# Loading a count table strip by strip, one piece behind each store, in place of one transfer per block

## The edit

Each block of the first pass is loaded in pieces of one strip, `load_strip`, one behind each store from step 400 on, in place of one transfer behind the eighth step after its last strip. The row of real destinations is loaded ahead of a block's first strip. A piece waits for the store of its own strip, eight steps back. The unloop waits for all pieces of its block (`block_in` counts them). The first pass begins at step 428 in place of 440, so that its last piece is issued at step 415 of the build for the unloop at step 420; before, the transfer was issued at step 415 for the unloop at step 432. The second and third pass load whole blocks as before.

```diff
--- before.py
+++ after.py
@@ -75,7 +75,7 @@
 HOTS = 4
 ABUF = 4
 ABLK = 3
-FIRST_AT = 440
+FIRST_AT = 428
 LAST_STEP = FIRST_AT + SPB * (VB + 2) - SPB + 26
 AT_UNLOOP, AT_HOT = (-8, -6), -4
 AT_S0, AT_S1, AT_S2, AT_TOP, AT_REST, AT_MID, AT_LOW = 20, 21, 22, 24, 29, 30, 35
@@ -395,13 +395,13 @@
         real_hot3 = rg[:, 768:768 + 4 * P].bitcast(bf16).rearrange("p (b n) -> p b n", b=4)
         agg_left3 = rg[:, 1280:1280 + 2 * P].rearrange("p (b n) -> p b n", b=2)
 
-        def strips_in(u):
-
-            return min((u + 1) * SPB + ES_TILES, BSLOTS - 1)
-
-        def load_at(u):
-
-            return strips_in(u) + BODY
+        def strip_in(k):
+
+            return min(k + 1 + ES_TILES, BSLOTS - 1)
+
+        def block_in(n):
+
+            return sum(16 * (1 + (VB_COLS[m] // STRIP if m < VB else 1)) for m in range(n % ABLK, n + 1, ABLK))
 
         def dense_at(step, offset):
 
@@ -519,33 +519,44 @@
             sp.dma_start(real_d[:, :], realT).then_inc(st_plan, 16)
 
 
-            def load_block(n):
-
-                u = n % VB
-                k = VB_COLS[u] // STRIP
-                if n < VB:
-                    for t in range(strips_in(u) - BODY + 1, strips_in(u) + 1):
-                        sp.wait_ge(strip_out[t % BODY], 16 * (t // BODY + 2))
+            def load_row(n):
+
                 if n >= ABLK:
                     sp.wait_ge(agg_done, n - ABLK + 1)
                 if n == 2 * VB + ABUF:
                     sp.dma_start(rows_view(5), io["x"].rearrange("(b p) d -> p b d", p=P)).then_inc(ld_x2, 16)
+                u = n % VB
                 sp.dma_start(real_row[:, n % ABLK, :], real_d[u:u + 1, :].broadcast_to([P, P])).then_inc(a_in[n % ABLK], 16)
+
+            def load_strip(k):
+
+                u, i = divmod(k, SPB)
+                if i == 0:
+                    load_row(u)
+                for t in range(strip_in(k) - BODY + 1 if k == 0 else strip_in(k), strip_in(k) + 1):
+                    sp.wait_ge(strip_out[t % BODY], 16 * (t // BODY + 2))
+                sp.dma_start(a_blk[u % ABLK][:, i * STRIP:(i + 1) * STRIP].rearrange("p (o r) k -> p o (r k)", o=1), A_d[:, k:k + 1, :]).then_inc(a_in[u % ABLK], 16)
+
+            def load_block(n):
+
+                u = n % VB
+                k = VB_COLS[u] // STRIP
+                load_row(n)
                 sp.dma_start(a_blk[n % ABLK][:, 0:VB_COLS[u]].rearrange("p (g r) k -> p g (r k)", r=STRIP), A_d[:, u * SPB:u * SPB + k, :]).then_inc(a_in[n % ABLK], 16)
 
             sp.wait_ge(ld_row, 48)
             sp.wait_ge(st_plan, 64)
-            loaded = 0
             for s in range(BSLOTS):
                 b = s % BODY
                 if b == 0:
                     rows = steps_at(mybir.EngineType.SP, 4 * s + 3 * BODY, BODY, A_ROWS - 1)
                 sp.wait_ge(evacuated, BANKS + s + 1)
                 sp.dma_start(A_d[:, bass.ds(rows[b], 1), :], strips[:, b:b + 1, :]).then_inc(strip_out[b], 16)
-                if loaded < VB and s == load_at(loaded):
-                    load_block(loaded)
-                    loaded += 1
-            for n in range(loaded, LAYERS * VB):
+                if 0 <= s - strip_in(0) - BODY < STRIPS:
+                    load_strip(s - strip_in(0) - BODY)
+            for k in range(BSLOTS - strip_in(0) - BODY, STRIPS):
+                load_strip(k)
+            for n in range(VB, LAYERS * VB):
                 load_block(n)
 
             sp.wait_ge(slot_out, SJ)
@@ -956,7 +967,7 @@
 
                 u, b = n % VB, n % ABLK
                 w = VB_COLS[u]
-                dve.wait_ge(a_in[b], 32 * (n // ABLK + 1))
+                dve.wait_ge(a_in[b], block_in(n))
                 if 0 <= u - 1 + j < BLOCKS:
                     at = a_blk[b][:, 0:w, u - 1 + j]
                     return dve.scalar_tensor_tensor(at, real_row[:, b, 0:w], slot_id[:, j:j + 1], at, ALU.not_equal, ALU.mult)
```

## The program it belongs to

```python
h = x @ W_pre + b_pre
loop_mask = (src != dst).astype(h.dtype)[:, None]
for l in range(3):
    msgs = h[src] * loop_mask
    agg = jax.ops.segment_sum(msgs, dst, num_segments=N)
    x_neigh = agg @ W_conv[l] + b_conv[l]
    h = jnp.concatenate([x_neigh, h], axis=-1) @ W_upd[l] + b_upd[l]
    h = jax.nn.relu(h)
# three more layers of other kinds follow; each has a layer norm ahead and a residual sum behind
```

## Baseline

| | |
|---|---|
| time, median of 3 runs | 5709.34 us (5703.62 to 5710.64) |
| profiled execution: time, span | 5705.32 us, 5703.5 us |
| busy in the span: TensorE, VectorE, ScalarE, GpSimd | 87%, 64%, 47%, 32% |
| mean granted TensorE clock | 0.953 of full speed |
| stores of the build | 1184 of 98 KB, issued from 112.0 to 1207.3 us |
| block loads of the three passes | 150 of up to 1568 KB, issued from 386.3 to 2110.0 us |
| HBM traffic | read 511.57 MB, written 134.42 MB |

### Profiler output for the unedited kernel

One profiled execution on the slowest core, in us unless ns is written; L12 is line 12 of the kernel. 1 busy time (PEld: TensorE's weight loads), 2 busy tenths in 40 slices (PEclk: granted clock), 3 DMA queues, 4 the chain that ended last, 5 costly groups with the idle time before them and its releaser, 6 DMA issues.

```text
span 5703.5 us, 104696 instructions
## 1 busy us (share of the span) xinstructions
PE 4958.1 (87%) x27719; PEld 3589.1 (63%) x27720; DVE 3632.5 (64%) x9506; ACT 2707.2 (47%) x7037; POOL 1836.9 (32%) x1948
## 2 busy tenths in 40 slices
PE   5879999999999997888888887688888888899998
PEld 3447777778888884444444444566665565677775
DVE  7987777754433435666666667455555555588886
ACT  4664444421111116767676666322222222488885
POOL 0000000001100004666666665566666666111111
PEclk9999999999999998988888898799999999999999
DMA  4456555655545552222222121333333333233330
GB/s 96 155 165 196 184 191 187 197 181 199 200 170 208 194 176 55 45 46 45 45 46 45 44 46 44 84 87 86 86 87 87 87 87 87 73 119 136 139 127 28
DMA packets 389109, 650.09 MB, mean 114 GB/s; under 512 B 91668, under 2 KB 330222, under 8 KB 363707
## 3 DMA queue, kind: packets, MB, share of 16 engines
q1 hardware_dynamic: 331370, 526.22, 28.0%
q0 software_dynamic: 57424, 120.01, 8.9%
HBM read 511.57 MB, written 134.42 MB: 113 GB/s over the span
## 4 chain that ended last, share of the span: by engine, by line
PE 52%; another core or an unknown queue 13%; DVE 10%; issue 9%; DMA 6%; ACT 5%; DVEq 3%; SPq 1%; POOL 1%; ACTq 0%; POOLq 0%
PE ps L1722 17%; PE ps L1843 12%; PE ps L1981 8%; DMA A_d<-scaled 6%; PE ps L1757 5%; PE ps L1842 2%; PE ps L1644 2%; DVE rg L1041 1%; DVE onehot L828 1%; ACT ps L1526 1%; DVE tabs L1305 1%; DVE planes L1141 1%; DVEq L460 1%; ACT planes L1531 1%
## 5 line engine op out<-in xcount | busy, mean ns | idle before, releaser
L1722 PE MATMUL ps<-planes 128*128 128x384 bf16 (+1 forms) x7350 | 1256.8, 329 | 2.8 <-issue 1.4
L608 POOL DMA_INDIRECT rg<-tab_L,tabs x832 | 803.5, 966 | 1071.0 <-DMA tab_L<-planes 589.1
L1722 PEld LDWEIGHTS ps<-planes 128*128 128x128 f16 (+1 forms) x7350 | 1039.2, 143 | 164.7 <-issue 14.6
L1479 ACT ACTIVATE scaled<-onehot,rg 128x128 f32<-128x128 f32 x2912 | 893.2, 388 | 397.7 <-PE ps L1843 200.6
L1843 PE MATMUL ps<-scaled,rg 128*128 128x512 f32 x1664 | 1029.0, 712 | 0.0
L1842 PEld LDWEIGHTS ps<-rg,onehot 128*128 128x128 f32 x1664 | 345.4, 216 | 745.6 <-issue 441.3
L1423 ACT ACTIVATE scaled<-ps 128x392 f16 x1184 | 539.8, 496 | 521.6 <-PE ps L1757 372.0
L1041 DVE TENSOR_SCALAR rg<-onehot,tabs 128x392 f16<-128x392 f16 x2368 | 624.0, 323 | 204.6 <-PE ps L1757 194.2
L838 DVE TENSOR_TENSOR planes<-planes,ps 128x128 f32 x832 | 239.3, 288 | 569.4 <-remote 470.4
L1981 PE MATMUL ps<-tabs,planes 128*128 128x256 f32 x2450 | 588.1, 392 | 12.7 <-DVE tabs L1305 10.4
L1757 PE MATMUL ps<-rg 128*128 128x392 f16 x2368 | 564.3, 353 | 20.6 <-DVE rg L1041 3.9
(11 more groups left out here) (273 smaller groups left out, 6963.5 us busy)
## 6 DMA issues: line engine op xcount, KB each, us to landing
planes<-A_d SPq DMA_DIRECT2D x196, 1568.0 KB, 8.4
A_d<-scaled SPq DMA_DIRECT2D x1184, 98.0 KB, 1.9
planes<-rows_d SPq DMA_DIRECT2D x209, 256.0 KB
rg<-tab_L,tabs POOLq DMA_INDIRECT x1248
planes<-tab_L,tabs POOLq DMA_INDIRECT x416
real_row<-real_d SPq DMA_DIRECT2D x200, 32.0 KB, 4.7
planes<-w_d SPq DMA_DIRECT2D x209, 9.0 KB
tab_L<-planes SPq DMA_DIRECT2D x7, 476.0 KB, 3.1
```

Source lines behind the costliest of these rows:

```text
L608: pool.indirect_dma_start(ring[:, q * GROUP + g, 0:width], None, table[:, :], bass.IndirectOffsetOnAxis(idxT[:, at:at + 1], 0)).then_inc(g ...
L1479: last = act.activation(scaled[:, s % 4, m * P:(m + 1) * P], onehot[:, q % 2, g, :], ACT.Copy, scale=ring[:, s, D + m:D + m + 1])
L1722: last = pe.matmul(ps_agg(u), a_blk[n % ABLK][:, 0:w, k], q_rows[n // VB % 2][:, k].rearrange("p t n -> p (t n)"), start=(k == 0), stop=(k ...
```

## On the chip

The kernel now needs 1.7% more time.

The change made the kernel slower. Timed beside each other, the changed kernel took 5803.39 us (median of 8 runs, 5789.18 to 5811.41) and the kernel before 5704.44 us (10 runs, 5695.46 to 5720.47): a ratio of 1.0167, with a 95% interval of 1.0154 to 1.018.

What follows compares the result with a forecast made beforehand. TensorE was taken to carry the overlap, interrupted by the block transfer. Terms: 40 (overlap) + 10 (entry) + 3 (earlier start) - 15 (given back) = 38 us saved, so 5671 us, range 5642 to 5702.

Steps and rivals of the forecast that it cites:

- SyncE's term: In the overlap, SyncE issues two transfers a step, close on 0.8 of 1.05 us; within the 15 us given back.
- the late last strip: At the unloop, the last strip is requested only five steps ahead; within the 15 us given back over 48 blocks.
- The block transfer did hold up the stores: In the overlap, the 1568 KB load delays stores, so TensorE waits for ScalarE; removing this gains 40 us.
- the entry: In the build at 380 to 420 us, first loads stall evacuations, losing about 14 us; 10 us counted as recovered.
- The other side: At the unloop, late pieces make VectorE wait over 1.5 us per block, giving back 72 us: 5728 us; slower 0.12.

## Review

### Why the prediction was wrong

The prediction was 5671 us, 38 us less than before; the changed kernel took 5803.39 us, 99 us more than the 5704.44 us beside it.

**Main cause: SyncE's issue rate.** In the stretch where the build of the count table and the first dense pass overlap, the changed kernel has SyncE issue a store and a load in each step, and SyncE can't do that at TensorE's pace. From 700 to 1180 us SyncE went through 402 steps, 1.19 us each. They are made up of 1.00 us for store and load (0.39 us to the load, 0.61 us to the next store: 402 us), 51 register loads of 0.57 us, one for eight steps (29 us), 26 loads of the row of real destinations, one for each block, of about 0.5 us (13 us), and issues that took longer than usual (about 27 us): 471 of 480 us. The rest is waits for a strip's store to land, and the engine waited for no strip. Before, it waited for strips 141.1 us of the same stretch. The build ended 103 us later, and the two profiled executions differ by 92 us in the whole. Four measurements stand behind that cause. With pieces of two and of four strips, so a half and a quarter of the loads, the kernel took 0.994 and 0.9921 of the time before. With as many pieces and an eighth of the bytes it still took 1.0176 of it. And with whole blocks as before and one transfer of 8 KB added in each step, which nobody waits for, it took 1.0295. On how little such an issue is, the Trainium skill, page DMA: Bandwidth & Descriptors, section Issuing engines are not separate DMA queues, says that the time on the sequencer to start a transfer is usually small relative to the transfer itself. By this trace that holds for one transfer (0.43 us of issue, 2.6 us to the landing) and misleads for many: the landings overlap, the issues don't.

**The step that failed** was SyncE's term. The prediction had "two transfers of about 0.33 us a step, so close on 0.8 us of a step of 1.05 us", and counted 15 us back for it and for the late last strip together. The 0.33 us is the issue of a store alone, and twice that is 0.66; what makes it 0.8 isn't said. The loads took 0.43 us, and 0.61 us from their start to the next store's; the register loads, the row and the slow issues were left out: 1.19 us a step measured in place of 0.8. Between pieces of four strips (0.9921 of the time before) and of one (1.0167) lie about 140 us, an estimate from the two ratios; the prediction had 15. With 1.05 us a step to be met, this is not a smaller gain, it is another engine that sets the pace. One half of it could have been read before: SyncE waited for strips 141 us in 450 steps, which is 0.31 us a step to spare. That a further transfer costs 0.61 us was measured in the changed kernel.

**What was right.** The block transfer did hold up the stores, and pieces removed that. In the changed kernel ScalarE's wait for landed stores went from 73.7 to 3.6 us of 480, and TensorE's wait for ScalarE from 23.5 to 0.5 us, but there a late SyncE alone can bring these waits back, as the later start of the pass below shows. The clean reading is with pieces of four strips, where SyncE keeps up: TensorE waited 0.2 us for ScalarE, and the gain was 40 us, by the kernel beside it (5654.32 against 5694.26 us), close to the 38 us forecast for the whole. That near match doesn't confirm each term (see the entry). TensorE's granted clock was then 1.00 from 700 to 1100 us, and the 784 steps from 400 on took 789 us, 1.01 us each.

**The entry**, where the first loads stall the build and the prediction counted 10 us back, did not get better with pieces of one strip: from 380 to 420 us 33 strips were evacuated, against 39 before. From 120 to 320 us a step took 0.65 us, with VectorE busy 197 of 200 us, and SyncE needs over 1 us for a pair. With pieces of four strips it was 41, and two more at 0.65 us are little over 1 us, with dense products already begun; so the 10 us were not seen in this window.

**The other side was named, and priced too low.** The prediction's way to a loss was "the short pieces land late behind SyncE's issues", with VectorE waiting over 1.5 us at each unloop (where it takes the loops out of a block), and 5728 us. VectorE did wait, 3.7 us in each of 26 waits, and starved TensorE (49.8 us for one-hots). But the lateness was priced as a delay at one point of each block, and it grows in every step until something stops it. A later unloop shows that: with the first pass begun four steps later, VectorE's wait fell from 97.2 to 54.0 us, ScalarE's for stores rose from 3.6 to 162.5 us, and the time stayed at 1.0177 of before. And with pieces of four strips VectorE waited 54.7 us too, and the kernel was faster.

**The clock is not the cause.** In the overlap TensorE's granted clock was at its lower level (half) for 116 of 934 us, and before for 34 of 821 us. In the kernel before, twelve matmuls with the count table took 2.11 us at a granted clock of 1.00 and 3.63 us at a mean of 0.56, so the lower level does cost TensorE time. But with the first pass begun four steps later it was granted for only 51 of 919 us, 17 us more than before, and the overlap still took 1.17 us a step, the kernel 1.0177 of the time before. So at most a small part of the loss hangs on the clock: SyncE works all the time at either level, and it sets the pace. How much of the last 17 us of the build (its last store at 1310.8 us, and at 1293.3 us with the later start) is the clock's, no run tells. With pieces of four strips the lower level was granted for only 14 of 789 us.

Left open: what holds an issue for 1 to 2.5 us now and then. It is there with an eighth of the bytes too (about 27 us in 480), so it isn't the bytes of the pieces. And no run issued the pieces from another engine than SyncE, which would take its load away without changing their number.

### What to carry to other kernels

Before splitting a transfer into n pieces, add up what the issuing engine does in one period, from the start-to-start times of its own timeline and with its register loads and waits, and compare that with the period of the engine that sets the pace; time that the issuer spends waiting for work is all that there is to spend. Cut only until the burst no longer blocks the queue: 16 pieces cost 1.7%, 8 gave 0.6% and 4 gave 0.8%. When a wait moves from one engine to another under a shift of the schedule and the time stays, look for an engine that hardly waits for anything.

### What the runs showed of the hardware

- A transfer costs SyncE 0.61 us from its start to the next store's start, though its issue is shown as 0.43 us, and this is the same for 98 KB, for 12 KB and for 8 KB. Behind a burst in the same queue issues take longer: of 375 transfers of 8 KB 98 took over 0.5 us and up to 1.6, and 75 of these lay within 6 us behind a block transfer of 1568 KB.
- 128 writes of 4 bytes in each of 784 steps, about 400 KB in all, made the kernel 12.8% slower and held the transfer engines at a share of 0.96 from 900 to 1100 us; 16 writes of 512 bytes kept the share at 0.53. The Trainium skill, page DMA: Bandwidth & Descriptors, section Specifications, puts the least transfer for line rate at 512 bytes and says that below this the engines do a read-modify-write. The trace agrees that such writes are dear; the mechanism itself no run here shows.
- Reads of 98 bytes per partition in place of 784 lowered the share from 0.65 to 0.39: with short reads from HBM to SBUF, also under 512 bytes, the trace shows no such price.
